# A decoder layer on one core: transposed probabilities in the experts' banks while these are free, the next scores between the halves, and another order of the first loads

**Profiler page.** One profiled execution on the slowest core, in us unless ns is written; L12 is line 12 of the kernel. 1 busy time (PEld: TensorE's weight loads), 2 busy tenths in 40 slices (PEclk: granted clock), 3 DMA queues, 4 the chain that ended last, 5 costly groups with the idle time before them and its releaser, 6 DMA issues.

```text
span 1004.7 us, 24374 instructions
## 1 busy us (share of the span) xinstructions
PE 884.5 (88%) x9104; PEld 545.8 (54%) x9104; DVE 694.8 (69%) x1674; ACT 471.5 (47%) x1091; POOL 401.6 (40%) x374
## 2 busy tenths in 40 slices
PE   3657668999999999999999999999999999998875
PEld 1334455665665556565656565656556565554543
DVE  2545465878777786868787877868687968864343
ACT  2333455454545465555545454645565454533201
POOL 3234444534443444344444434444444444431000
PEclk9976878999999999999999999999999999999899
DMA  5010106355361809072543617090715335263571
GB/s 185 1 32 2 32 2 135 69 106 108 67 136 35 176 11 199 13 152 59 115 97 73 128 44 167 13 198 10 161 51 124 88 84 107 53 128 79 113 146 45
DMA packets 59474, 89.01 MB, mean 89 GB/s; under 512 B 3376, under 2 KB 22064, under 8 KB 59184
## 3 DMA queue, kind: packets, MB, share of 16 engines
q1 hardware_dynamic: 59440, 88.54, 40.0%
HBM read 83.28 MB, written 5.24 MB: 88 GB/s over the span
## 4 chain that ended last, share of the span: by engine, by line
PE 31%; issue 28%; POOL 22%; ACT 6%; DVE 6%; DMA 5%; SPq 1%; POOLq 0%; DVEq 0%; ACTq 0%
POOL probs L889 10%; PE expert_sum L322 5%; POOL q_exp L856 5%; DMA gate_bc<-gate_rows 4%; PE four L485 2%; POOL k_exp L856 2%; POOL q2T L878 2%; PE third L403 2%; DVE row_max L781 2%; DVE probs L777 2%; ACT probs L616 2%; PE hid L314 2%; POOL x1b_tok L905 1%; PE four L284 1%; PE four L432 1%
## 5 line engine op out<-in xcount | busy, mean ns | idle before, releaser
L322 PE MATMUL expert_sum<-hidden,vals_sb 128*128 128x512 f32 x512 | 262.2, 594 | 0.0
L889 POOL TENSOR_TENSOR probs<-probs,row_max 128x512 f32<-128x512 f32 x128 | 133.5, 1043 | 312.1 <-DVE row_max L781 312.1
L709 DVE SCALAR_TENSOR_TENSOR hidden<-hid,gate_bc 128x512 f32<-128x512 f32 x256 | 174.8, 684 | 95.8 <-PE hid L316 62.2
L314 PE MATMUL hid<-x2T_hi,keys_hi 128*128 128x512 f32 x256 | 151.4, 591 | 11.9 <-DVE hidden L709 10.7
L610 ACT ACTIVATE probs<-probs 128x512 f32<-128x512 f32 x64 | 40.4, 632 | 240.9 <-POOL probs L889 240.9
L485 PE MATMUL four<-const,probs 128*128 128x128 f32 x512 | 89.8, 308 | 48.7 <-DVE simT L785 19.9
L777 DVE TENSOR_TENSOR probs<-four,const 128x512 f32<-128x512 f32 x128 | 87.6, 684 | 56.2 <-PE four L367 40.0
L322 PEld LDWEIGHTS expert_sum<-hidden,vals_sb 128*128 128x128 f32 x512 | 96.7, 189 | 22.8 <-issue 1.0
L485 PEld LDWEIGHTS four<-const,probs 128*128 128x128 f32 x512 | 60.0, 152 | 80.4 <-ACT probs L616 31.0
L316 PE MATMUL hid<-x2T_hi,keys_lo 128*128 128x512 f32 x256 | 101.1, 395 | 0.0
L315 PE MATMUL hid<-x2T_lo,keys_hi 128*128 128x512 f32 x256 | 100.5, 392 | 0.0
(11 more groups left out here) (114 smaller groups left out, 1426.6 us busy)
## 6 DMA issues: line engine op xcount, KB each, us to landing
gate_bc<-gate_rows SPq DMA_DIRECT2D x32, 1024.0 KB, 16.2
gate_bc<-gate_rows SPq DMA_DIRECT2D x64, 256.0 KB, 4.6
gate_bc<-gate_rows SPq DMA_DIRECT2D x32, 512.0 KB, 8.7
xT<-in_x_T SPq DMA_DIRECT2D x16, 256.0 KB, 17.3
cT<-in_ctx_T SPq DMA_DIRECT2D x16, 256.0 KB, 11.0
x_tok<-in_x SPq DMA_DIRECT2D x16, 256.0 KB, 11.3
out<-out_tok SPq DMA_DIRECT2D x16, 256.0 KB, 2.3
gate_bc<-in_keys_T SPq DMA_DIRECT2D x1, 1024.0 KB, 9.5
```

What stands on the lines that cost most here:

```text
L314: mm(HB[k % 2][:, :], hi, x2T_hi[:, :], start=True, stop=False)
L322: mm(Y[:, :], vals_sb[:, k, :], hidden[k % 4][:, :], start=(k == 0), stop=(k == BLOCKS - 1)).then_inc(pe_y, 1)
L709: v.scalar_tensor_tensor(out=hidden[k % 4][:, :], in0=HB[k % 2][:, :], scalar=0.0, in1=gate_bc[:, k, :], op0=ALU.max, op1=ALU.mult).then_i ...
L889: gp.tensor_tensor(s, s, top, ALU.subtract).then_inc(shifted, 1)
```

**Timings so far.**

| what | value |
|---|---|
| median of 3 runs | 1005.29 us (1003.73 to 1005.90) |
| profiled execution | 1006.52 us, its span 1004.7 us |
| TensorE matmuls busy | 884.5 us, 88% of the span |
| VectorE busy | 694.8 us, 69% |
| ScalarE busy | 471.5 us, 47% |
| GpSimd busy | 401.6 us, 40% |

**Task.**

```python
def layer(x, ctx):
    x = layernorm(x + attn(x))            # 16 heads of 8, causal softmax(q k^T / sqrt(8)) v
    x = layernorm(x + retention(x, ctx))  # q from x, k and v from ctx, xpos turned, q k^T * decay, no softmax,
                                          # norm per head, times silu(x g_w^T + g_b), out_w, + out_b
    x = layernorm(x + experts(x))         # 32 experts of 64; sigmoid gates, top 4 of 32 kept
    return x                              # experts: sum over e of relu(x keys_e) * gate_e @ values_e
```

**Modification.** While `g is None`, the transposes write `hid0` and `hid1` in place of `B4`, ScalarE copies from there, and the scores of the next pair are issued between the transposes of the two halves. Their wait on the copies becomes a wait on the masks, and VectorE's next mask waits for the transposes that read the `probs` it overwrites. The input is loaded first and the constant table by ScalarE's queue; the waits for the biases, and the negated gate bias, move to the end of the first attention turn.

```diff
         @block.sync
-            sp.dma_start(const[:, :], consts).then_inc(consts_in, 16)
+            sp.dma_start(xT[:, :], x_T[0]).then_inc(xT_in, 16)
             sp.dma_start(wT[:, :], w_T).then_inc(w_in, 16)
-            sp.dma_start(xT[:, :], x_T[0]).then_inc(xT_in, 16)
...
         # scores(p), TensorE
                         if p == 0:
                             pe.wait_ge(qT_set, a + 1)
                             pe.wait_ge(v_set, 4 * a + 4)
+                        elif g is None:
+                            pe.wait_ge(masked, 8 * a + 2 * p)
                         else:
                             pe.wait_ge(probsT_set, 8 * a + 2 * p)
...
+                def probs_turned(p, n):
+                    if t is not None and n == 0 and g is not None:
+                        pe.wait_ge(decayed, 8 * t + 2 * p + 1)
+                    pe.wait_ge(exp_set, 8 * a + 2 * p + n + 1)
+                    dst = HB[n] if g is None else B4[:, n, :]
+                    for c in range(4):
+                        last = tr(dst[:, c * P:(c + 1) * P], probs[n][:, c * P:(c + 1) * P], ident)
+                    last.then_inc(pe_probsT, 1)
...
                 for p in range(PAIRS):
-                    if r is not None:
+                    if r is not None and (p == 0 or a is None or g is not None):
                         scores(p)
...
                     if a is not None:
-                        for n in range(2):
-                            if t is not None and n == 0:
-                                pe.wait_ge(decayed, 8 * t + 2 * p + 1)
-                            pe.wait_ge(exp_set, 8 * a + 2 * p + n + 1)
-                            for c in range(4):
-                                last = tr(B4[:, n, c * P:(c + 1) * P], probs[n][:, c * P:(c + 1) * P], ident)
-                            last.then_inc(pe_probsT, 1)
+                        probs_turned(p, 0)
+                        if g is None and p + 1 < PAIRS:
+                            scores(p + 1)
+                        probs_turned(p, 1)
...
         # ScalarE
-            act.wait_ge(bias_in, 32)
-            run(gb_neg[:, :], gb[:, :], ACT.Copy, scale=-1.0).then_inc(gb_set, 1)
+            nc.scalar.dma_start(const[:, :], consts).then_inc(consts_in, 16)
             act.wait_ge(consts_in, 16)
-            act.wait_ge(gb_set, 1)
...
-                            run(probsT[n][:, :], B4[:, n, :], ACT.Copy).then_inc(probsT_set, 1)
+                            run(probsT[n][:, :], HB[n][:, :] if g is None else B4[:, n, :], ACT.Copy).then_inc(probsT_set, 1)
...
                 if t is None and a is not None:
+                    act.wait_ge(bias_in, 32)
+                    run(gb_neg[:, :], gb[:, :], ACT.Copy, scale=-1.0).then_inc(gb_set, 1)
+                    act.wait_ge(gb_set, 1)
                     act.wait_ge(experts_in, 16 * 2)
...
         # VectorE
-            dve.wait_ge(bias_in, 32)
...
                             after(dve, sum_set, i - 1)
+                            if g is None and p > 0:
+                                dve.wait_ge(pe_probsT, i - 1)
```

**After the run.** Run time went down by 0.89%.

The changed kernel takes 995.78 us (median of 4 runs, 994.41 to 998.36) against 1005.18 us of the kernel before in the same comparison: ratio 0.9911, 95% interval 0.9886 to 0.9937. That is 9.4 us less. Its profiled execution took 998.36 us, the longest of its four, with a span of 996.6 us, so the two traces differ by 8.1 us.

A forecast was written before the change was run, and what follows sets the result against it. Loop over tiles bound by TensorE; start and three turns before the experts by a chain through all engines. 1005.3 - 1.6 + 0.3 - 5.9 - 2.8 + 3.4 = 998.8 us, range 995.5 to 1002.5.

The forecast's parts named there:

- The start: Before the first mask: value products no longer wait behind the bias waits, input comes earlier; 1.6 us saved, 0.3 given back.
- The first turn: Masks of successive pairs some 5.65 us apart instead of 7.63; three boundaries save 1.95 us each, 5.9 us.
- The second turn: Scores also need GpSimd's expansion; two pairs shrink to about 7.1 us, the third lengthens to about 9.4; 2.8 us saved.
- The third turn: Scores now stand ahead of products VectorE waits for between pairs; 0.6 + 1.6 + 1.2 us, 3.4 us lost.
- strongest way to the other side: TensorE slow in third attention turn, about 7 us lost; constants 2 us late, second gains nothing: about 1008 us; slower 0.03.
- The loop: Over the tiles, after the start and three turns: bound by TensorE, keeps its order; no saving or loss entered.
- the moved negation: Negated gate bias, moved out of the kernel's start: gives back 0.3 us.

**Why the prediction was right in the sum and wrong in its terms.**

I forecast 998.8 us, 995.5 to 1002.5 (the terms as written add up to 998.7); it took 995.8, 9.4 less than before. The main cause of the gain is that in the three turns without experts the next scores no longer wait for the copies of the transposed probabilities, since these leave from other banks. With these banks and the new start, but the scores still behind both halves, the kernel took 994.3 us against 1004.3. Of these ten us 2.8 are the start's, measured alone at 1001.5 against 1004.3, and 1.4 to 1.7 come from the loop's shorter turns, which leaves some 5.6 for the banks; the masks of the first two turns show 2.3 and 3.1.

The forecast priced the gain with the scores between the halves, the conspicuous part of the change. Against the banks alone that place brought nothing on balance: 995.8 us with it, 994.3 without, ratios of 0.9911 and 0.9902 whose intervals overlap. By the traces it shortened the first turn by 3.95 us (20.62 to 16.67) and the second by 2.15 (23.31 to 21.16), and lengthened the third by 7.7 (28.17 to 35.86). Of the second turn's share little is sure: the same code took 23.07 us there in the kernel whose third turn alone was put back.

That the sum came out near is in part luck. By the traces the third turn lost 4.3 us more than forecast, while the start saved 1.3, the second turn 2.45 and the loop and what follows 1.8 more than forecast.

- **The start** was forecast at 1.6 us, with 0.3 given back; it saved 2.9 us at the first mask. The idle 1.67 us in front of the value products went, as forecast. I had feared that the constants over the other queue would land late; the first product started 0.4 us earlier instead. The other 0.8 us are pace: the value products took 1.71 instead of 2.08 us of the chain, and the first scores 0.69 us instead of 1.16 in the timeline (0.76 against 1.23 of the chain).
- **The first turn** was right: masks 5.56 us apart against a forecast of 5.65, 6.2 us saved against 5.9. The chain was fully visible: half the transposes, scores, mask.
- **The second turn** was forecast to save 2.8 us and saved 5.25 in this trace. Pairs came 7.31, 7.36 and 6.49 us apart, forecast at about 7.1, 7.1 and 9.4. The gate's product was on the chain to the last mask as forecast, but at 0.93 us instead of 1.71, and the weighted sums, transposes and scores behind it ran at the fast pace too. In the kernel whose third turn alone was put back, the same code had the gate at 1.72 us and the last pair at 8.43, and saved 3.3. So the path was right, and most of the surplus is pace.
- **The third turn** is the term that failed: 0.6 + 1.6 + 1.2 us of loss forecast for its three pairs, 2.09 + 3.91 + 1.70 measured. The mechanism was right: scores put ahead of the second half delay the output projection, the gate and the selection, for which VectorE waits between the pairs. With the third turn's order put back, everything else changed, the kernel took 988.1 us, a ratio of 0.9835 to before against 0.9911 for the change: 7.6 us, of which its trace shows 5.9 in the third turn. The size was off for two reasons. The scores first waited for GpSimd's expansion, which the forecast named for the second turn only: they start 5.21 us after the mask in the first two pairs, where the second half's transposes started after 4.57. And they took 1.94 to 2.01 us of the chain at the slow pace, where in the kernel before the second pair's scores had taken 1.19; in the second pair the transposes and the gate behind them slowed down as well. The chain of that pair, before and after:

```profile
135.29 0.66 PE four L485 x4
135.95 0.88 PE third L497 x2
```

```profile
122.86 1.01 POOL q_exp L867
123.87 0.35 issue
124.22 1.16 PE four L360 x16
125.38 0.85 PE four L368 x16
126.23 1.04 PE hid L381 x4
127.28 1.72 PE third L506 x2
```

With the durations of the fast pace in these places the three pairs would have lost about 4.1 us, an estimate from these rows; the other 3.6 are pace. The forecast had this as a part of its strongest way to the other side, with TensorE slow in the third turn and about 7 us lost; that part came true, and the constants landing late and a second turn without gain did not.

The window views show the pace of the second pair (columns: window and its length in us; busy time of TensorE's matmuls, TensorE's weight loads, VectorE, ScalarE and GpSimd; granted clock, DMA share, GB/s). First the kernel before, then the changed one, each up to the mask that opens the third pair of the third turn:

```profile
131.00:139.00 8.00, 3.79 (x84) 2.11 (x73) 6.26 (x19) 4.42 (x11) 4.08 (x4) 1.00 0.01 2
```

```profile
119.00:131.00 12.00, 7.81 (x106) 4.63 (x106) 6.36 (x19) 4.33 (x10) 4.08 (x4) 0.50 0.00 1
```

The work is nearly the same (84 matmuls and 106, since the weighted sums had begun before the first window): VectorE 6.3 us in both, TensorE 3.8 us at clock 1.00 and 7.8 at 0.50, the higher and the lower of its levels (2.4 and 1.2 GHz). What made TensorE slow there in one kernel and fast in the other stays open. The Trainium skill, "TensorE: Matmul & The Clock Gate", Part 1, says that the engine is throttled by default and that activity releases it, and that the moment varies between runs; the traces agree as far as the same turn shows both levels in two kernels, and the same code of the second turn both paces.

- **The loop** was taken as untouched, since its order is the same. Each of its turns became 0.12 us shorter (55.05 to 54.93). In the kernel before, with nothing but VectorE's wait added ahead of the loop, where it is always met already, a turn took 54.95 us, and the kernel 1003.5 us against 1006.3, both on another chip. So these waits are enough for it, without the freed banks. Where they shift VectorE's program to is the likely reason, but no run shows it. The Trainium skill, "Runtime: NRT & Kernel Launch", section "Instruction fetch mechanics", says that instructions are fetched in blocks and that a taken branch can force a new fetch; no run here shows whether that is behind it.
- **Between the first and second turn** 1.3 us were given back, where 0.3 had been forecast for the moved negation: 0.2 us from the moved negation (fourth mask to the copy of the keys 7.78 us before, 8.00 after), the rest mostly from TensorE's products at the slow pace, where the kernel before ran part of them fast (q product 1.05 us of the chain before, 1.72 after). The stretches between the later turns became 1.0 us shorter.

**What to carry to other kernels.**

A buffer that a later stage owns is free while the pipeline fills, and moving a result there removes a wait without touching the order. Moving work ahead in an engine's queue is another thing: it pays where the next consumer waits for that work alone (the first turn, 3.95 us), and costs where the same consumer must first take something that now comes behind it (the third), so the condition should be drawn turn by turn. Before such a move, list what the consumer's own queue waits for between the two points. And before a stretch's difference is put down to a change, look at the same stretch in a trace that has the same code there: the second turn took 21.16 and 23.07 us.

**What the runs showed of the hardware that was not expected.**

- A wait that is always met, ahead of a loop on VectorE, changed the loop's turn from 55.05 to 54.95 us; a difference of some tenths of a per cent can come from code that does no work, and needs a control of its own.
- The same instructions ran at either pace in the same turn of different kernels: sixteen scores in 0.69 or 1.16 us, four transposes in 0.66 or 1.11. In the third turn some 3.6 of the 7.7 us lost are of this kind, by the estimate above.
- The granted clock in the window view did not always go with the durations: it reads 1.00 for the first turn of the kernel before (18.5 to 49.0 us) and 0.53 for the changed one (15.6 to 40.0), and four transposes took 1.11 us in both. The second pair's mask started 1.27 us after the first of the sixteen scores in both kernels (24.86 to 26.13, 19.87 to 21.14), which goes with the durations and not with the reading.
